# A reordered opening in an adaptive-norm attention and expert kernel: wide products on ones, first weights in three parts, other places for statistics and turns

**Profiler page.** The page is one execution under the profiler, slowest core; times in us unless marked ns, Lnnn a source line. Parts: engine busy times, 40 slices in busy tenths (PEclk is TensorE's granted clock), DMA queues, the critical chain, the costliest instruction groups (busy, mean ns, idle before and its releaser), DMA issues.

```text
span 901.2 us, 18091 instructions
## 1 busy us (share of the span) xinstructions
PE 879.4 (98%) x6022; PEld 808.6 (90%) x6022; DVE 623.0 (69%) x1453; ACT 506.3 (56%) x1475; POOL 370.4 (41%) x358
## 2 busy tenths in 40 slices
PE   7999999999999999999999999999998999999997
PEld 6899999999999999999988878888888899999886
DVE  5757676666667566656566656985778877777788
ACT  3645464645555454646454546665565767677722
POOL 3159991606007025031070044477756444444400
PEclk9999999999999999999999999999999999999999
DMA  6999999201010010012000120053937344447392
GB/s 198 348 311 295 309 297 300 77 2 54 1 54 1 2 54 1 1 54 94 1 24 25 63 94 24 22 176 129 350 123 267 101 132 126 126 125 249 122 289 94
DMA packets 81289, 115.26 MB, mean 128 GB/s; under 512 B 6953, under 2 KB 69806, under 8 KB 80944
## 3 DMA queue, kind: packets, MB, share of 16 engines
q1 hardware_dynamic: 38144, 55.80, 19.3%
q10 hardware_dynamic: 36192, 41.12, 16.3%
q0 software_dynamic: 6864, 17.19, 5.3%
HBM read 54.35 MB, written 59.60 MB: 126 GB/s over the span
## 4 chain that ended last, share of the span: by engine, by line
PE 77%; DVE 10%; ACT 4%; issue 4%; POOL 3%; DMA 1%; SPq 1%; DVEq 0%; ACTq 0%; POOLq 0%
PE bank L1689 32%; PE bank L1773 12%; PE bank L2166 7%; PE bank L1848 6%; PE bank L1827 5%; PE bank L2182 3%; PE bank L1836 3%; POOL hs L731 3%; PE bank L2186 2%; PE bank L2147 2%; PE bank L2122 1%; DVE hid_area L1114 1%; PE bank L2173 1%; PE bank L2174 1%; DVE work L1175 1%
## 5 line engine op out<-in xcount | busy, mean ns | idle before, releaser
L1114 DVE TENSOR_TENSOR hid_area<-bank,hid_area 112x128 fp32r<-112x128 f32 (+3 forms) x321 | 136.2, 425 | 79.5 <-ACT hid_area L833 31.1
L813 ACT ACTIVATE work<-bank,bqk_sb 128x256 f32<-128x256 f32 x192 | 78.3, 485 | 83.0 <-PE bank L1773 81.1
L746 POOL DMA_INDIRECT ys<-y_ring,dest x79 | 80.2, 1015 | 87.0 <-ACT y_ring L1021 81.5
L458 POOL TENSOR_TENSOR arena_a<-raw,fixed 128x512 fp32r<-128x512 f32 x21 | 23.6, 1126 | 208.5 <-DMA bv_sb<-in_bv 208.5
L1689 PE MATMUL bank<-arena_a,tok_area 128*128 128x256 f32 x768 | 107.4, 289 | 0.0
L2166 PE MATMUL bank<-wE,hid_area 128*128 x474 | 96.5, 339 | 4.1 <-DVE hid_area L1114 4.0
L1689 PE MATMUL bank<-hid_area,x_area 128*128 128x512 f32 x384 | 100.4, 400 | 0.0
L1689 PEld LDWEIGHTS bank<-arena_a,tok_area 128*128 128x128 f32 x768 | 95.8, 190 | 0.0
L2166 PEld LDWEIGHTS bank<-wE,hid_area 128*128 128x128 f32 x474 | 75.2, 190 | 6.8 <-issue 6.4
L1689 PEld LDWEIGHTS bank<-hid_area,x_area 128*128 128x128 f32 x384 | 68.2, 189 | 12.5 <-DVE hid_area L1114 0.5
L1206 DVE TENSOR_TENSOR work<-bank,bv_sb 128x512 f32<-128x512 f32 x64 | 44.2, 691 | 48.1 <-PE bank L1689 44.9
(11 more groups left out here) (218 smaller groups left out, 2042.9 us busy)
## 6 DMA issues: line engine op xcount, KB each, us to landing
hs<-h_even ACTq DMA_DIRECT2D x1, 36448.0 KB, 145.2
work<-hs SPq DMA_DIRECT2D x79, 134.0 KB, 2.2
we_raw<-in_we SPq DMA_DIRECT2D x16, 608.0 KB, 8.1
y_all<-ys SPq DMA_DIRECT2D x8, 1024.0 KB, 10.9
raw<-in_wqkv SPq DMA_DIRECT2D x8, 768.0 KB, 5.2
work<-in_x SPq DMA_DIRECT2D x4, 512.0 KB, 5.4
acc<-h_even SPq DMA_DIRECT2D x1, 2048.0 KB, 18.7
raw<-in_w SPq DMA_DIRECT2D x2, 1024.0 KB, 5.8
```

Of the source, the lines that this page charges most:

```text
L746: pool.indirect_dma_start(out=ys, out_offset=bass.IndirectOffsetOnAxis(ap=dest[:, i:i + 1], axis=0), in_=y_blk[i % Y_RING], in_offset=None ...
L813: last = nc.scalar.activation(qk_parts[:, j % 2, h, half, x], both_of(of)[:, x], ACT.Identity, bias=bqk_sb[:, r, HG * x + h:HG * x + h + 1])
L1114: return nc.vector.tensor_tensor(target, whole, high.bitcast(f32), ALU.subtract)
```

**Starting point.**

| what | value |
|---|---|
| time, median of 3 runs | 902.01 us (900.31 to 902.41) |
| the profiled execution: its own time, its span | 902.97 us, 901.2 us |
| TensorE products, busy | 879.4 us (98% of the span) |
| VectorE, ScalarE, GpSimd, busy | 623.0, 506.3, 370.4 us |
| the chain that ended last, TensorE's share | 77% |
| TensorE busy in 10.40 to 14.20 us | 1.96 of 3.80 us |
| TensorE busy in 36 to 42 us | 3.78 of 6.00 us |
| TensorE's waits up to 65 us | 2.5 us for `tok_area` of ScalarE, 1.4 us for the ones, 1.1 us each for the two steps of the first softmax, 0.6 us for a normalisation, 0.2 us for a load |

**Task.**

```python
ada = (timestep_embed @ ada_w + ada_b)[:, None, :]            # 16 x 6*256
shift1, scale1, gate1, shift2, scale2, gate2 = jnp.split(ada, 6, axis=-1)
x1 = _ln(x) * (1.0 + scale1) + shift1                         # x: 16 x 128 x 256
qkv = (x1 @ qkv_w + qkv_b).reshape(Bc, Tc, 3, H, DH)          # H = 16 heads, DH = 128
q, k, v = (qkv[:, :, 0], qkv[:, :, 1], qkv[:, :, 2])
attn = jax.nn.softmax(jnp.einsum('bthd,bshd->bhts', q, k) * scale, axis=-1)
attn_out = jnp.einsum('bhts,bshd->bthd', attn, v).reshape(Bc, Tc, INNER) @ out_w + out_b
x = x + gate1 * attn_out
x2 = _ln(x) * (1.0 + scale2) + shift2
x = x + gate2 * (gelu(x2 @ ffn_w1 + ffn_b1) @ ffn_w2 + ffn_b2)
# then a mixture of 16 experts, 4 for each token, and a shared expert, added to the input
```

**Modification.** TensorE's opening products on ones are 11 of 512 columns, and 5 more of them stand behind the first turn; before, there were 24 of 128 columns. Their operand is a part of `hid_area`, set by GpSimd's first instruction. The identity is loaded behind the condition and the bias. The first pair's weights are loaded in three parts (q, k, v), and each part gets its high and low halves by itself. VectorE makes the second group's statistics ahead of the first modulation; their aggregation follows that modulation. The second turn and the second part of the modulation vector move behind the fourth projection tile, the third turn behind the sixth tile, the fourth turn behind the first projection of the next unit. The third turn uses banks 4 and 5 and the fourth banks 6 and 7; before it was the other way round. ScalarE's and VectorE's modulations of the fourth group stand between the two halves of the first unit's softmax, and GpSimd splits the first output weights behind all four inverse roots. The diff (declarations of semaphores and moved but equal function bodies left out):

```diff
-WARM = 24
+WARM = 11
+FILL = 5
...
+        warm_r = hid_area[:, 2048:2048 + N]
...
-        TURN1 = [bank[2:4], bank[4:6], bank[6:8], bank[4:6]]
+        TURN1 = [bank[2:4], bank[4:6], bank[4:6], bank[6:8]]
...  SyncE
             load_x(0)
-            sp.dma_start(id_sb[:, :], ident).then_inc(s_const_loaded, 16)
             sp.dma_start(cond_sb[:, :, :], condT).then_inc(s_const_loaded, 16)
             sp.dma_start(bias_sb[:, :], bias).then_inc(s_const_loaded, 16)
+            sp.dma_start(id_sb[:, :], ident).then_inc(s_const_loaded, 16)
...
-                    sp.dma_start(raw_qkv[r], wqkv[hg]).then_inc(s_wqkv0_loaded, 16)
+                    for i in range(3):
+                        some = slice(HG * DH * i, HG * DH * (i + 1))
+                        sp.dma_start(raw_qkv[r][:, :, some], wqkv[hg][:, :, some]).then_inc(s_wqkv0_loaded[i], 16)
...  GpSimd
+            pool.memset(warm_r.bitcast(f32), 1.0).then_inc(s_warm, 1)
             pool.memset(h_even[:, 0:HROW], 0.0).then_inc(s_zeros, 1)
...
                 own = inverse_root(g, g % 2, own)
-                if g == 0:
-                    pool.wait_ge(s_heads_loaded[0], 64)
-                    split(pool, wo_hl[:, 0], raw_o[0], s_wo_split, own + 1)
-                    own += 1
+            pool.wait_ge(s_xhat, TG)
+            pool.wait_ge(s_heads_loaded[0], 64)
+            split(pool, wo_hl[:, 0], raw_o[0], s_wo_split, own + 1)
+            own += 1
...  ScalarE
-            act.wait_ge(s_wqkv0_loaded, 16)
-            nc.scalar.activation(flat(wqkv_hl[:, 0, 0]), flat(raw_qkv[0]), ACT.Copy).then_inc(s_wqkv0_high, 1)
+            def high_wqkv0(i):
+                some = slice(HG * DH * i, HG * DH * (i + 1))
+                act.wait_ge(s_wqkv0_loaded[i], 16)
+                nc.scalar.activation(wqkv_hl[:, 0, 0, :, some], raw_qkv[0][:, :, some], ACT.Copy).then_inc(s_wqkv0_high, 1)
+
+            high_wqkv0(0)
             act.wait_ge(s_ada, 1)
             modulate1(0)
             high1(0, 0)
+            high_wqkv0(1)
             high1(0, 1)
+            high_wqkv0(2)
             act.wait_ge(s_heads_loaded[0], 64)
-            project(0, 0, 0)
-            project(0, 0, 1)
+            for tile in range(2 * HG):
+                project(0, 0, tile)
             modulate1(1)
...
-            project(0, 0, 2)
             high1(1, 0)
             high1(1, 1)
-            project(0, 0, 3)
             modulate1(2)
             high1(2, 0)
             high1(2, 1)
-            modulate1(3)
-            attend(0, 0, True, None, lambda m: high1(3, m))
+            def last_group(m):
+                if m == 0:
+                    modulate1(3)
+                else:
+                    high1(3, 0)
+                    high1(3, 1)
+
+            attend(0, 0, True, None, last_group)
...  VectorE, the new order in full
             own = statistics1(0, own)
             normalise1(0)
             dve.wait_ge(s_const_loaded, 48)
             dve.wait_ge(s_ada_mm, 1)
             own = modulation(0, 4, own)
-            dve.wait_ge(s_wqkv0_high, 1)
-            nc.vector.tensor_tensor(flat(wqkv_hl[:, 0, 1]), flat(raw_qkv[0]), flat(wqkv_hl[:, 0, 0]).bitcast(f32),
-                                    ALU.subtract).then_inc(s_wqkv_split, 1)
+            def low_wqkv0(i, done):
+                some = slice(HG * DH * i, HG * DH * (i + 1))
+                dve.wait_ge(s_wqkv0_high, i + 1)
+                low_half(wqkv_hl[:, 0, 1, :, some], raw_qkv[0][:, :, some], wqkv_hl[:, 0, 0, :, some]).then_inc(done, 1)
+
+            low_wqkv0(0, s_wqkv0_low)
+
+            dve.wait_ge(s_x_loaded[1], 16)
+            own = statistics_of_rows(lambda b: x_in[1][:, b], own)
             dve.wait_ge(s_ada, 1)
             modulate1(0)
+            variances(1, own)
             low1(0)
-            own = statistics1(1, own)
             normalise1(1)
+            low_wqkv0(1, s_wqkv0_low)
+            low_wqkv0(2, s_wqkv_split)
             own = statistics1(2, own)
             modulate1(1)
             normalise1(2)
             low1(1)
-            own = statistics1(3, own)
             dve.wait_ge(s_ada_mm, 2)
             own = modulation(4, 8, own)
-            normalise1(3)
-            modulate1(2)
+            own = statistics1(3, own)
             dve.wait_ge(s_heads_loaded[0], 64)
             for tile in range(2):
                 project_v(0, 0, tile)
-            modulate1(3)
+            modulate1(2)
+            normalise1(3)
             base = own
-            head(0, 0, base)
+            head(0, 0, base, lambda: modulate1(3))
...  TensorE
-            pe.wait_ge(s_zeros, 3)
-            for _ in range(WARM):
-                nc.tensor.matmul(bank[0][:, 0:P], ones_r[:, :], ones_r[:, :], start=True, stop=True)
+            def keep_busy(many):
+                for _ in range(many):
+                    nc.tensor.matmul(bank[1][:, :], warm_r[:, 0:P], warm_r, start=True, stop=True)
+
+            pe.wait_ge(s_warm, 1)
+            keep_busy(WARM)
             pe.wait_ge(s_const_loaded, 48)
             modulation(0, 4)
             turn1(0)
+            keep_busy(FILL)
             for tile in range(6):
...
-                if tile == 1:
+                if tile == 3:
                     turn1(1)
-                if tile == 3:
                     modulation(4, 8)
-                if tile == 4:
-                    turn1(2)
-            turn1(3)
+            turn1(2)
             scores(0, 0, 0)
             pe.wait_ge(s_mod_low, KD * 2)
             project(0, 1, 0)
+            turn1(3)
             scores(0, 0, 1)
-            pe.wait_ge(s_mod0, TG)
-            pe.wait_ge(s_mod1, TG)
+            pe.wait_ge(s_mod0, TG - 1)
+            pe.wait_ge(s_mod1, TG - 1)
             second_half(0, 0, True)
             scores(0, 1, 0)
             pe.wait_ge(s_mod_low, KD * 3)
             project(0, 2, 0)
             scores(0, 1, 1)
+            pe.wait_ge(s_mod0, TG)
+            pe.wait_ge(s_mod1, TG)
             output(0, 0)
```

More of the change, by code:

```diff
@@ L353, in adaln_moe_kernel @@
         s_mod_low = sem("s_mod_low")
-        s_wqkv0_loaded = sem("s_wqkv0_loaded")
+        s_wqkv0_loaded = [sem(f"s_wqkv0_loaded_{i}") for i in range(3)]
         s_wqkv0_high = sem("s_wqkv0_high")
+        s_wqkv0_low = sem("s_wqkv0_low")
+        s_warm = sem("s_warm")
         s_wqkv_split = sem("s_wqkv_split")
@@ L1095, in by_batch, with statistics_of_rows, variances @@
                 return ap.rearrange("p (b t) -> p b t", b=BG)
-            def statistics(source, r, own):
+            def statistics_of_rows(source, own):
                 for b in range(BG):
                     nc.vector.bn_stats(out=stats[:, b], in_=source(b)).then_inc(s_vector_step, 1)
-                dve.wait_ge(s_vector_step, own + BG)
+                return own + BG
+            def variances(r, own):
+                dve.wait_ge(s_vector_step, own)
                 for b in range(BG):
@@ L1103, in statistics @@
                 last.then_inc(s_var, 1)
-                return own + BG
+            def statistics(source, r, own):
+                own = statistics_of_rows(source, own)
+                variances(r, own)
+                return own
             def normalise(g, source, target, r):
@@ L1145, in low1 @@
                         .then_inc(s_mod_low, 1)
[L1147 to L1151, removed]
-            dve.wait_ge(s_wqkv0_high, 1)
-            nc.vector.tensor_tensor(flat(wqkv_hl[:, 0, 1]), flat(raw_qkv[0]), flat(wqkv_hl[:, 0, 0]).bitcast(f32),
-                                    ALU.subtract).then_inc(s_wqkv_split, 1)
-            dve.wait_ge(s_ada, 1)
-            modulate1(0)
-            low1(0)
-            own = statistics1(1, own)
[L1159 to L1163, removed]
-            own = statistics1(3, own)
-            dve.wait_ge(s_ada_mm, 2)
-            own = modulation(4, 8, own)
-            normalise1(3)
             def add_part(it, j, c, of, kept, h, half):
@@ L1175, in add_part, with head @@
                 nc.vector.tensor_tensor(here, both_of(of), here, ALU.add).then_inc(s_qk_added, 1)
-            def head(it, j, base):
+            def head(it, j, base, between=None):
                 for m in range(2):
+                    if m == 1 and between:
+                        between()
                     if m == 1 and seven(it, j + 1):
@@ L1224, in tail @@
                         project_v(it, j + 1, m)
-            modulate1(2)
+            own = statistics1(0, own)
+            normalise1(0)
+            dve.wait_ge(s_const_loaded, 48)
+            dve.wait_ge(s_ada_mm, 1)
+            own = modulation(0, 4, own)
+            def low_wqkv0(i, done):
[5 more added lines that the diff above has]
+            own = statistics_of_rows(lambda b: x_in[1][:, b], own)
+            dve.wait_ge(s_ada, 1)
+            modulate1(0)
+            variances(1, own)
+            low1(0)
+            normalise1(1)
+            low_wqkv0(1, s_wqkv0_low)
+            low_wqkv0(2, s_wqkv_split)
```

(17 more changed lines are left out.)

**After the run.** The edit hardly moved the run time (+0.38%).

The changed kernel is slower: 906.60 us median of 20 runs against 902.88 us. The ratio of the times, from all 40 runs, is 1.0038 with a 95% interval of 1.0027 to 1.0050, so about 3.4 us (the medians are 3.7 us apart).

The account below looks back on a forecast made before the run. The opening, up to 42 us, was taken as bound by a chain across engines, not TensorE's load. A gain of 2.4 less 1.5, 0.9 us, carried to the end, gave 901.1 us, within 899.2 to 902.7.

Parts of the forecast that it names:

- That the change is worth just what it moves the start of the first values product: Opening: TensorE has no gap from that product, at 41.82 us, so only moving its start counts; 0.9 us sooner.
- Three weight loads put the second group's tokens about 0.9 us later, and its statistics now stand ahead of that modulation: Opening, before the first modulation: tokens about 0.9 us later, set against the gains; the statistics' new place got no figure.
- 2.4 us sooner: First negated maximum, which began at 35.97 us: expected about 2.4 us sooner.
- the hoped-for gains: Opening: about 1.8 us from wide products in the first modulation and some 0.8 us from VectorE's small add.
- Wide products lift the rate, about 1.8 us: First modulation's 16 products, 3.60 us at about half rate: if wide products lift TensorE's rate, about 1.8 us go.
- The small add: VectorE's add, 1.03 us while GpSimd split the output weights; with that split later, some 0.8 us go.
- the feared 1 us: First unit's softmax: the output-weight split beside it might hold VectorE's scalar operations about 1 us, twice.
- 1.49 us onto the chain of 5.6 us: First softmax: ScalarE's fourth-group modulation, 1.49 us, moves between the exponentials, onto the chain from negated maximum to values product.
- the sum: Start of the first values product: 2.4 less 1.5, so 0.9 us sooner, all carried to the end.
- The route named to a slower time: Opening: TensorE's early rate stays low and the output-weight split holds VectorE about 1 us twice; then 903.5 us.

Follow-up runs that it names:

- both edits: Changed kernel with the second group's tokens loaded ahead of the output weights and the fourth group's turn and modulations back ahead of the first softmax; 0.9975 of the time before.

**Why the prediction was wrong.**

The forecast was 901.1 us, a gain of 0.9 us; the time was 906.6 us against 902.9 us. A slowdown of over 0.3% had been given a chance of 0.06.

**The main cause.** The change adds two separate costs to the path in the opening, and together they are more than its gains. First, VectorE, which runs its list in order, stood 3.04 us for the second group's tokens, because their statistics were put ahead of the first modulation while the tokens landed only at 13.5 us. Issuing that load ahead of the output weights' loads, and nothing else, took the kernel from 1.0038 to 1.0002 of the time before, about 3.3 us; keeping the late load but moving the statistics behind the modulation and the low half of the k weights gave about 2.4 us. (Moving the statistics back behind the modulation alone gave nothing, 1.0041: in that order TensorE stood 2.56 us for the k weights, and why all of the gain went is open.) Second, ScalarE's modulation of the fourth group lies between the two sets of exponentials of the first softmax; with it and that group's turn put back ahead of the softmax the ratio fell to 1.0007, about 2.8 us. With the sooner load and the fourth group's old place together, the kernel took 0.9975 of the time before: the rest of the change is a gain, which the two costs hid.

**That the change is worth just what it moves the start of the first values product** held in part. That start moved by 3.65 us, and the scores of the second unit by 5.25 us, because what stood behind the start became slower too. Of the 5.25 us, 4.34 us were left at 621 us and about 3.4 us in the times. With the statistics put back alone that start came 3.3 us sooner and the time did not fall, so the start does not settle the time by itself.

**"Three weight loads put the second group's tokens about 0.9 us later, and its statistics now stand ahead of that modulation"** is the step that failed most. The first half was about right: SyncE took 1.98 us for three issues where one had taken 0.43, the load was issued 1.75 us later, and the tokens landed 1.2 us later in the two traces (0.1 to 1.2 us later over all six kernels that issue the load this late). The second half was named and given no price. VectorE was free for the statistics at 10.5 us, and the tokens came at 13.5 us, so VectorE stood 3.04 us and the first modulation behind it waited too. An estimate from the same rows: with the tokens at the 12.3 us of the kernel before, VectorE would still have stood about 1.8 us. The first negated maximum came 1.93 us later, where 2.4 us sooner was forecast. With the load issued sooner, and nothing else, it began at 33.77 us, 2.20 us sooner than in the kernel before; with the load late and the statistics behind the modulation and the low half of the k weights, at 33.47 us. So the hoped-for gains were sized about right, and the wait that was left out turned them into a loss.

**"Wide products lift the rate, about 1.8 us"**: the first modulation's products took 2.21 us instead of 3.60, so 1.4 us went. It did not last. From 9 to 22 us the granted clock was 0.50 of full, so the first turn took 1.97 us as before (1.95). With the narrow products put back the time was the same within its interval (1.0050, 1.0031 to 1.0069).

**The small add** took 0.18 us instead of 1.03, as forecast, with GpSimd's split out of its way. The split now lay beside the first negated maximum, which took 0.52 us instead of 0.18: 0.34 us of the feared 1 us, and once, because the second maximum began behind the split. In both traces VectorE's instruction ended just behind GpSimd's first instruction of the split (11.97 and 11.93 us before, 38.42 and 38.39 us after), so what it lost was the rest of that instruction's time. With the fourth group put back, the split ended at 36.25 us, ahead of the maximum, and the maximum took 0.17 us. The Trainium skill's "GPSIMD Engine Reference", section "Specifications", states that GpSimd shares its SBUF interfaces with VectorE, with contention for VectorE's instructions in a 2-port performance mode or with two SBUF inputs. The rows agree with the contention; which mode these two instructions are in, no row shows.

**"1.49 us onto the chain of 5.6 us"** was right in size: 1.40 us lay on the chain, which, counted from the start of the maximum, became 7.57 us instead of 5.85 with the 0.34 us above. What the step lacked was the consequence, which the sum put at nothing. TensorE waited 1.84 us before the values product instead of 1.10, after a stretch with other gaps, and the granted clock then fell to its lower level: the scores of the second unit came 8.17 us behind the values product instead of 6.57, another 1.60 us. With that wait filled by eight products on ones the distance was 6.58 us again at a granted clock of 1.00, and the ratio fell to 1.0010, with an interval of 0.9994 to 1.0027. The Trainium skill's "TensorE: Matmul & The Clock Gate", Part 1, states that the slow clock is the default and that activity lifts it. The filled wait agrees with that.

**The route named to a slower time**, a low early rate and GpSimd's split beside the softmax, with 903.5 us, was not the one taken.

**What to carry to other kernels.**

Moving work ahead on an engine that runs in order moves its waits ahead as well: look up when its data will land in the new order of loads, and put the load first if it is late. One load cut in three costs the issuing engine three issues (here 1.98 us instead of 0.43), and the loads behind them are issued later by that. A wait put onto the path of TensorE can cost more than its length (here 1.60 us behind a wait of 1.84 us), so compare the stretch behind the wait at both clock levels, and try whether products on ones in the gap bring the difference back.

**What the runs showed of the hardware that had not been expected.**

The trace's granted clock can be silent on the slow start. In the kernel before it stands at 1.00 from 7 to 22 us in the busy times by stretch:

```profile
7.00:10.40 3.40, 3.40 (x16) 3.40 (x17) 1.38 (x4) 1.48 (x1) 1.08 (x2) 1.00 1.01 242
...
9.00:22.00 13.00, 9.92 (x37) 7.71 (x37) 10.26 (x27) 5.39 (x9) 5.06 (x4) 1.00 0.49 166
```

Yet 16 products of the modulation took 3.60 us there, from 7 us, and 32 took 3.64 us from 25 us. In the kernel after, where the column reads 0.50, the first turn of eight transposes took as long as before the change (1.97 and 1.95 us), against 1.04 us for the second turn, at a granted clock of 1.00. In the changed kernel with the narrow products put back, the column reads 1.00 again from 9 to 22 us, and the first turn took 1.95 us. So durations of equal instructions tell the rate more surely than that column.

The clock also fell without any gap in TensorE's work: in the changed kernel it was 0.66 of full from 28 to 33 us, though TensorE was busy all the time from 22 us, and what it had done just before was eight transposes and 32 products of 16 columns. The 24 products behind them, in the changed kernel and in the one with the statistics put back alone:

```profile
29.18 4.51 PE L1723 MATMUL bank<-arena_a,tok_area 128*128 128x256 f32 x24
27.25 3.11 PE L1721 MATMUL bank<-arena_a,tok_area 128*128 128x256 f32 x24
```

They took 4.4 to 5.5 us, partly at the lower clock, in the changed kernel and in five of its seven variants. They took 3.1 us, at a clock of 1.00, in the other two: the one with the statistics put back alone and the one with both edits. TensorE's order up to there is the same in all of these but the one with narrow products on ones. What decides it was not tried.
